# Router products of the last batch moved ahead on TensorE, other PSUM banks, group sums by transposition, and the first weight splits moved into the attention rounds

**Profile.** One profiled execution on the slowest core, in us unless ns is written; L12 is line 12 of the kernel. 1 busy time (PEld: TensorE's weight loads), 2 busy tenths in 40 slices (PEclk: granted clock), 3 DMA queues, 4 the chain that ended last, 5 costly groups with the idle time before them and its releaser, 6 DMA issues.

```text
span 302.8 us, 4135 instructions
## 1 busy us (share of the span) xinstructions
PE 282.9 (93%) x1388; PEld 227.2 (75%) x1388; DVE 193.5 (64%) x449; ACT 136.1 (45%) x241; POOL 76.2 (25%) x83
## 2 busy tenths in 40 slices
PE   8689999999997498799999999999999999999991
PEld 3468778778775387698888888888888888888870
DVE  3779888769789967976573644457864354443441
ACT  4658628538458123746757324332343333432210
POOL 3343632621435807720730000001400000000004
PEclk9999999999999779999999999999999999999998
DMA  6992972953960023220000000000300000000003
GB/s 199 352 374 73 347 256 109 375 212 117 384 228 37 35 88 105 68 74 2 6 4 2 0 0 0 0 0 0 141 0 1 0 0 0 0 0 0 0 0 139
DMA packets 13055, 28.21 MB, mean 93 GB/s; under 512 B 1320, under 2 KB 2088, under 8 KB 12528
## 3 DMA queue, kind: packets, MB, share of 16 engines
q1 hardware_dynamic: 11584, 24.02, 22.0%
q0 software_dynamic: 1456, 4.00, 4.1%
HBM read 21.59 MB, written 6.43 MB: 93 GB/s over the span
## 4 chain that ended last, share of the span: by engine, by line
PE 80%; DVE 8%; DMA 5%; issue 2%; POOL 2%; ACT 2%; POOLq 0%; SPq 0%; DVEq 0%
PE E L936 11%; PE E L938 11%; PE E L937 11%; PE X L936 9%; PE X L937 9%; PE X L938 8%; PE P L938 5%; PE P L937 5%; PE P L936 5%; DMA ctx_raw<-in_ctxT 3%; PE P L962 2%; PE P L969 2%; DMA xrow<-out,id_get 1%; PE X L976 1%; PE T L976 1%
## 5 line engine op out<-in xcount | busy, mean ns | idle before, releaser
L481 ACT ACTIVATE att<-E,b1c 128x512 f32<-128x512 f32 (+2 forms) x38 | 23.5, 620 | 70.7 <-PE E L938 70.6
L389 POOL DMA_INDIRECT out<-xrow,id_put x8 | 8.6, 1070 | 136.5 <-DVE xrow L858 134.6
L474 ACT ACTIVATE w_hi<-w_raw 128x512 fp32r<-128x512 f32 (+1 forms) x38 | 23.6, 628 | 38.5 <-PE P L938 38.1
L816 DVE TENSOR_TENSOR w_lo<-w_raw,w_hi 128x512 fp32r<-128x512 f32 x32 | 22.0, 688 | 17.0 <-ACT w_hi L474 17.0
L936 PE MATMUL X<-attT_hi,xT_hi 128*128 128x512 f32 x64 | 27.1, 423 | 4.0 <-DVE xrow L642 4.0
L320 POOL TENSOR_TENSOR xT_lo<-xT_raw,xT_hi 128x512 fp32r<-128x512 f32 x16 | 20.4, 1291 | 35.3 <-ACT xT_hi L410 35.3
L811 DVE TENSOR_TENSOR w_lo<-w_raw,w_hi 128x512 fp32r<-128x512 f32 x34 | 23.3, 686 | 6.4 <-ACT w_hi L471 6.1
L937 PE MATMUL X<-attT_lo,xT_hi 128*128 128x512 f32 x64 | 25.9, 405 | 0.0
L938 PE MATMUL X<-attT_hi,xT_lo 128*128 128x512 f32 x64 | 25.8, 402 | 0.0
L936 PE MATMUL E<-xT_hi,w_hi 128*128 128x512 f32 x64 | 24.9, 389 | 0.0
L937 PE MATMUL E<-xT_lo,w_hi 128*128 128x512 f32 x64 | 24.9, 389 | 0.0
(11 more groups left out here) (224 smaller groups left out, 701.1 us busy)
## 6 DMA issues: line engine op xcount, KB each, us to landing
xT_raw<-in_xT SPq DMA_DIRECT2D x4, 1024.0 KB, 5.3
xrow<-in_x SPq DMA_DIRECT2D x4, 1024.0 KB, 7.5
w_raw<-in_w1T SPq DMA_DIRECT2D x4, 1024.0 KB, 9.7
w_raw<-in_w2T SPq DMA_DIRECT2D x4, 1024.0 KB, 12.4
out<-xrow SPq DMA_DIRECT2D x16, 256.0 KB, 3.5
ctx_raw<-in_ctxT SPq DMA_DIRECT2D x3, 512.0 KB, 4.5
ctx_raw<-in_ctxT SPq DMA_DIRECT2D x2, 256.0 KB, 3.5
wqk_raw<-in_wqkT SPq DMA_DIRECT2D x1, 256.0 KB, 3.1
```

The source lines that it names most:

```text
L389: pool.indirect_dma_start(out_rows[:, :], bass.IndirectOffsetOnAxis(ap=id_put[:, r:r + 1], axis=0), xg[:, r, :], None, bounds_check=N - 1, ...
L474: act.activation(w2_hi[:, slot], w2_raw[:, bass.ds(f, 1), :].rearrange("p a h -> p (a h)"), ACT.Copy).then_inc(w2_hi_ok, 1)
L481: act.activation(g[:, slot, cols], h_ps[slot][:, cols], ACT.Gelu, bias=b1c[:, bass.ds(f, 1)]).then_inc(gelu_ok, 1)
L816: dve.tensor_tensor(w2_lo[:, slot], w2_raw[:, bass.ds(f, 1), :].rearrange("p a h -> p (a h)"), f32(w2_hi[:, slot]), ALU.subtract).then_inc ...
```

**Timings so far.**

| what | us |
|---|---|
| time, median of 3 | 305.36 (305.34 to 306.07) |
| profiled execution, its own time / span | 304.58 / 302.8 |
| PE busy / idle in 24 to 87 us | 63.0 / 0 |
| PE busy in 87 to 104 us, 104 to 118 us (granted clock 0.95, 0.81) | 11.73 of 17, 13.63 of 14 |
| DVE: past, chunk, first vals, u, su (lines 773, 775, 779, 764, 766) | 0.86, 1.26, 1.30, 0.60, 1.15 |
| last residual row done, first gather starts | 110.4, 113.38 |
| PE in the expert part, 128 to 200 us | 72.0 of 72 |

**Computes.**

```python
# 4 batches of 512 tokens, H = 512; context 512 x 256 a batch; D = 128; all f32
def attention(xn, ctx, Wq, bq, Wk, bk):
    q = ctx @ Wq.T + bq ; k = ctx @ Wk.T + bk
    att = softmax(q @ k.T)                    # 512 x 512 a batch
    return einsum('bln,bmn->blm', xn, att)    # xn @ att.T
x = x + attention(layernorm(x), ctx, ...)
# routed FFN on all 2048 tokens: 8 experts share w1, w2; top 2; capacity 128 an expert
t = layernorm(x)
logits = t @ router_w.T ; probs = softmax(logits) ; top_p, top_i = top_k(probs, 2)
pos  = place of each choice in its expert (running count, first choices first)
keep = pos < 128
h = gelu(t @ w1.T + b1) @ w2.T + b2           # F = 2048, for kept tokens only
x = x + sum over both choices of where(keep, h, 0) * prob
```

**Patch.** Both group sums become four transpositions into a whole PSUM bank (`group_turn`), and DVE adds the four groups with a reduction over a strided view. In the last round PE issues both router products between halves of the last two `x_att` of the batch before, and the transpositions of the attention come behind them, into the energy banks; DVE takes g and both sets of logits sums earlier, and the last residual tile of that batch later. The third and fourth products of the last batch get the banks T1 and E1, so they wait for no residual row; their residual rows come behind the one-hot tiles. Seven weight splits (w1 0 to 3, w2 0 to 2) go into rounds 1 to 3 on ScalarE and GpSimd, with w1 loaded by columns; the GpSimd split of the first expert rows waits for the one-hot tiles.

```diff
@@ -132,7 +130,7 @@
         rt_mv = sb("rt_mv", [E, 2])
         rcw = sb("rcw", [P, HC, GW])
         grw = sb("grw", [P, HC, GW])
-        lg2 = sb("lg2", [P, LT, 2 * E])
+        lg2 = sb("lg2", [P, 2, LT, 2 * E])
         lgt = sb("lgt", [P, LT, E])
         raw = sb("raw", [P, NT, E])
         top = sb("top", [P, NT, 8])
@@ -180,18 +178,23 @@
         w2_slot = lambda s: s if s < W2_SLOTS else s % 2
         HEAD = [EARLY + 2] + [2] * (NB - 1)
 
+        AHEAD_W1, AHEAD_W2 = [[], [0], [1, 2], [3]], [[], [0], [1], [2]]
+
         Eb = [bank("E0"), bank("E1")]
         Tb = [bank("T0"), bank("T1")]
         Xb = [bank("X0"), bank("X1")]
         Pb = [bank("P0"), bank("P1")]
-        G_ps, L_ps = Pb[1][:, 0:LT * E], Pb[1][:, 64:64 + LT * 2 * E]
+        by_group = lambda ps, w: ps[:, :].rearrange("p (t j c) -> p t c j", t=LT, j=GRP)[:, :, 0:w, :]
+        G_ps, L_ps = Pb[0], Pb[1]
         pos_ps = Pb[0][:, 0:2 * E * NT]
         rank_ps, id_ps = Pb[1][:, 400:400 + NT], Pb[1][:, 432:432 + 2 * RT]
 
         energy_bank = lambda b, t: Xb[t - 2] if b == 0 and t >= 2 else Eb[t % 2]
 
         proj_bank = lambda b, i: Tb[i] if b == 1 else Eb[i]
-        attT_bank = Xb + Tb
+
+        attT_bank = lambda b, n: (Xb + Tb)[n] if b < B - 1 else (Eb + Tb)[n]
+        xm_bank = lambda b, t: Xb[t % 2] if b < B - 1 or t < 2 else (Tb[1], Eb[1])[t - 2]
         h_ps, acc = Eb, [Xb[0], Xb[1], Pb[0], Pb[1]]
 
         rows_step = lambda r: r if r < TB else TB + (r - TB) // 2
@@ -202,7 +205,7 @@
         ctx0_in = [sem(f"ctx0_in{c}") for c in range(CC)]
         ctx_in, xT_in = sem("ctx_in"), sem("xT_in")
         x_in = [sem("x_in0"), sem("x_in1")]
-        w_in = sem("w_in")
+        w_in = [sem(f"w_in{i}") for i in range(B)]
         consts, cchain = sem("consts"), sem("cchain")
         wqk_split, ctx_split, xT_split = sem("wqk_split"), sem("ctx_split"), sem("xT_split")
         dve_chain = sem("dve_chain")
@@ -250,8 +253,9 @@
             def load_weights(i):
 
                 q = FT // B
-                sp.dma_start(w1_raw[:, i, :], w1_d[:, i, :]).then_inc(w_in, 16)
-                sp.dma_start(w2_raw[:, i * q:(i + 1) * q, :], w2_d[:, i * q:(i + 1) * q, :]).then_inc(w_in, 16)
+                cols = slice(i * q * P, (i + 1) * q * P)
+                sp.dma_start(w1_raw[:, :, cols], w1_d[:, :, cols]).then_inc(w_in[i], 16)
+                sp.dma_start(w2_raw[:, i * q:(i + 1) * q, :], w2_d[:, i * q:(i + 1) * q, :]).then_inc(w_in[i], 16)
 
             sp.wait_ge(ctx_split, CC)
             sp.dma_start(ctx_raw[:, :, :], ctx_d[1]).then_inc(ctx_in, 16)
@@ -306,8 +310,6 @@
                                pattern=[[-1, P]], channel_multiplier=1)
             pool.memset(scan_keep[:, :, 0:1], 0.0)
             cons(pool.iota(iota_e[:, :], [[1, E]], base=0, channel_multiplier=0, allow_small_or_imprecise_dtypes=True))
-            cons(pool.iota(group_d[:, :, :], [[-GW, GRP], [-1, 2 * E]], base=0, channel_multiplier=1,
-                           allow_small_or_imprecise_dtypes=True))
             pool.engine_nop().then_inc(consts, 1)
 
             def lo_ctx(b):
@@ -327,10 +329,24 @@
                 cons(pool.iota(ap[:, :], [[step_, ap.shape[1]]], base=base, channel_multiplier=mult,
                                allow_small_or_imprecise_dtypes=True))
             pool.engine_nop().then_inc(consts, 1)
+            def early_w1(s):
+                pool.wait_ge(w1_hi_ok, s + 1)
+                pool.tensor_tensor(w1_lo[:, w1_slot(s)], w1_raw[:, :, s * P:(s + 1) * P], f32(w1_hi[:, w1_slot(s)]),
+                                   ALU.subtract).then_inc(early_w1_ok, 1)
+
+            def early_w2(s):
+                pool.wait_ge(w2_hi_ok, s + 1)
+                pool.tensor_tensor(w2_lo[:, w2_slot(s)], w2_raw[:, s, :], f32(w2_hi[:, w2_slot(s)]),
+                                   ALU.subtract).then_inc(early_w2_ok, 1)
+
             for b in range(-1, B - 1):
                 nb = b + 1
                 if nb + 1 < B:
                     lo_ctx(nb + 1)
+                for s in AHEAD_W1[nb]:
+                    early_w1(s)
+                for s in AHEAD_W2[nb]:
+                    early_w2(s)
                 for t in range(LT - 1):
                     lo_xT(nb, t)
                 pool.wait_ge(var_ok, nb + 1)
@@ -341,24 +357,9 @@
                     power(rsf[:, 0:1], vef[:, 0:1], rsf_ok)
 
 
-            def early_w1(s):
-                pool.wait_ge(w1_hi_ok, s + 1)
-                pool.tensor_tensor(w1_lo[:, w1_slot(s)], w1_raw[:, :, s * P:(s + 1) * P], f32(w1_hi[:, w1_slot(s)]),
-                                   ALU.subtract).then_inc(early_w1_ok, 1)
-
-            def early_w2(s):
-                pool.wait_ge(w2_hi_ok, s + 1)
-                pool.tensor_tensor(w2_lo[:, w2_slot(s)], w2_raw[:, s, :], f32(w2_hi[:, w2_slot(s)]),
-                                   ALU.subtract).then_inc(early_w2_ok, 1)
-
-            for s in range(W1_SLOTS):
-                early_w1(s)
-            for s in range(W2_SLOTS):
-                if s == 1:
-                    pool.wait_ge(xgT_hi_ok, 1)
-                    pool.tensor_tensor(xg0_lo, xg0_raw, f32(xg0_hi), ALU.subtract).then_inc(xg0_lo_ok, 1)
-                early_w2(s)
-
+            pool.wait_ge(xgT_hi_ok, 1)
+            pool.wait_ge(hot_ok, 1)
+            pool.tensor_tensor(xg0_lo, xg0_raw, f32(xg0_hi), ALU.subtract).then_inc(xg0_lo_ok, 1)
 
             def gather(r):
                 pool.indirect_dma_start(xg[:, r, :], None, out_rows[:, :],
@@ -415,7 +416,7 @@
 
             def hi_attT(b, t):
                 act.wait_ge(attT_done, LT * b + t + 1)
-                act.activation(attT_hi[:, t, :], attT_bank[t][:, :], ACT.Copy).then_inc(attT_hi_ok, 1)
+                act.activation(attT_hi[:, t, :], attT_bank(b, t)[:, :], ACT.Copy).then_inc(attT_hi_ok, 1)
 
             for c in range(CC):
                 act.wait_ge(ctx0_in[c], 16)
@@ -435,6 +436,13 @@
                 for t in range(LT):
                     act.activation(xrow[:, b % 2, t, :], xrow[:, b % 2, t, :], ACT.Identity,
                                    bias=nmr[:, t:t + 1]).then_inc(xadj_ok, 1)
+
+            def hi_w1(s, f, slot):
+                act.activation(w1_hi[:, slot], w1_raw[:, :, bass.ds(f * P, P)], ACT.Copy).then_inc(w1_hi_ok, 1)
+
+            def hi_w2(s, f, slot):
+                act.activation(w2_hi[:, slot], w2_raw[:, bass.ds(f, 1), :].rearrange("p a h -> p (a h)"),
+                               ACT.Copy).then_inc(w2_hi_ok, 1)
 
             for b in range(-1, B - 1):
                 nb = b + 1
@@ -450,6 +458,12 @@
                     hi_qk(1, 1)
                 if nb >= 1 and not last:
                     hi_ctx(nb + 1)
+                if nb == 1:
+                    act.wait_ge(w_in[0], 32)
+                for s in AHEAD_W1[nb]:
+                    hi_w1(s, s, w1_slot(s))
+                for s in AHEAD_W2[nb]:
+                    hi_w2(s, s, w2_slot(s))
                 hi_xT(nb, 0)
                 act.wait_ge(g1_done, nb + 1)
                 act.activation(g_sb[:, :], Pb[0][:, :], ACT.Copy).then_inc(g1_ok, 1)
@@ -467,13 +481,6 @@
                 hi_xT(nb, 3)
             less_mean(B - 1)
 
-            def hi_w1(s, f, slot):
-                act.activation(w1_hi[:, slot], w1_raw[:, :, bass.ds(f * P, P)], ACT.Copy).then_inc(w1_hi_ok, 1)
-
-            def hi_w2(s, f, slot):
-                act.activation(w2_hi[:, slot], w2_raw[:, bass.ds(f, 1), :].rearrange("p a h -> p (a h)"),
-                               ACT.Copy).then_inc(w2_hi_ok, 1)
-
             def gelu(s, f, slot, cols=slice(0, BLK)):
                 act.wait_ge(l1_done, s + 1)
                 if not isinstance(s, int) or s >= 2:
@@ -496,13 +503,10 @@
                                row_bank(r)[:, :].rearrange("p (k t) -> p k t", k=HC), ACT.Copy).then_inc(xgT_hi_ok, 1)
 
 
-            act.wait_ge(w_in, 16 * 2 * B)
+            for i in range(1, B):
+                act.wait_ge(w_in[i], 32)
             act.wait_ge(b_in, 32)
             norm_rows(0)
-            for s in range(W1_SLOTS):
-                hi_w1(s, hidden(s), w1_slot(s))
-            for s in range(W2_SLOTS):
-                hi_w2(s, s, w2_slot(s))
             act.wait_ge(xgT_done, 1)
             act.activation(xg0_raw, row_bank(0)[:, :].rearrange("p (k t) -> p k t", k=HC), ACT.Copy)
             act.activation(xg0_hi, row_bank(0)[:, :].rearrange("p (k t) -> p k t", k=HC), ACT.Copy).then_inc(xgT_hi_ok, 1)
@@ -593,9 +597,6 @@
                 dve.tensor_tensor(ctx_lo[:, c], ctx_raw[:, c], f32(ctx_hi[:, c]), ALU.subtract).then_inc(ctx_split, 1)
 
             dve.wait_ge(consts, 1)
-            chain(dve.tensor_scalar(group_d[:, :, :], group_d[:, :, :], 0.0, None, ALU.is_equal))
-            chain(dve.tensor_reduce(sel[:, :], group_d[:, :, :].rearrange("p g c -> p c g"), AX.X, ALU.add))
-
             dve.wait_ge(rt_in, 16)
             chain(dve.bn_stats(rt_bn[:, :], rt[:, :]))
             chain(dve.bn_aggr(rt_mv[:, :], rt_bn[:, :]))
```

(67 more changed lines are left out.)

**Estimate beforehand.** PE was taken to set the pace from the second attention round to 87 us, one DVE routing chain from 90 us on. 305.4 - 1.0 (rounds) - 6.5 (routing path) = 297.9 us, range 294.5 to 301.0.

**Outcome.** Change in run time: -2.7%.

The changed kernel takes 298.84 us (median of 4 executions, 296.76 to 304.34) against 305.72 us before (305.34 to 307.08); ratio 0.9732, interval 0.9678 to 0.9786. The ratio leaves out the one slow execution of 304.34 us. On a second chip it took 298.14 us (296.92 to 301.09) against 306.56 us: 0.9691, interval 0.9615 to 0.9768. The predicted 297.9 us lies 0.9 us off.

A forecast was written before the change was run, and what follows sets the result against it.

The forecast's parts named there:

- Stretched operations, 7.4 to 1.9 us, 5.5 us less: Routing chain on DVE: u, su, past, chunk, rrow and two of vals shrink once GpSimd's weight splits move away, 5.5 us less.
- PE saves 2.2 us in the rounds, early splits take 1.2 us back, 1.0 us left: First three rounds: transposes replacing group-sum products save 6 x 0.36 us; wider reductions, weight splits and later rstd cost 1.2 us.
- A bank of its own for the last residual product removes its wait of 4.02 us and the half clock: Fourth residual product: PE neither waits 4.02 us nor falls to half clock afterwards, and DVE's wait of 1.79 us goes.
- Logits 0.3 us later and 0.4 back, the last row at 103.3 us: Last batch: logits start 0.3 us later behind the moved residual tile, regain 0.4; last residual row ends at 103.3, not 110.4.
- The sum: Whole kernel: 305.4 less 1.0 in the rounds and 6.5 of some 7 us on the routing path, 297.9 us.
- GpSimd's split of the first expert rows: Before layer 1: starts only after the one-hots, so only 6.5 of some 7 us earlier were counted.
- The clock: After the last residual product: with its own bank, PE no longer falls to half clock; no separate size given.
- The other side: Stretched DVE times not GpSimd's doing, rounds 1 to 3 each lose over 2 us: near 307 us; slower 0.03.

The follow-up runs named there:

- run 13: Not a label: part of "run 13 times", the kernel before, unedited, in 13 executions on a third chip, 304.93 to 309.48 us.

**Why the prediction was right, and where its terms were not.**

**The main cause.** The kernel became 6.9 us faster (8.4 us on the second chip) mainly because GpSimd no longer splits weights while DVE computes the routing. Before, DVE's small SBUF operations between the counts and the one-hot tiles ran beside 10 us of GpSimd subtractions and were stretched: 0.93 us for a 128x16 operation that takes 0.17 alone. Three things show it. With only the weight splits moved (and w1 loaded by columns), and PE's wait before the expert part filled with five unused matmuls, the kernel took 299.67 us against 305.54 us (ratio 0.9765, interval 0.9655 to 0.9875), near the whole change's 298.14 us against 306.56 (0.9691). With everything but the moved splits, and PE kept busy in its wait, it took 305.86 us, a ratio of 1.0006. With GpSimd given such work again in the changed kernel the operations went back to 0.95 us. On the lock behind it the Trainium skill ("SBUF — State Buffer", Who interferes with whom) says that a VectorE instruction with two SBUF inputs contends with a GpSimd instruction that reads SBUF, the later one being blocked until the first is finished. The traces agree: beside GpSimd operations of 1.28 us the 128x16 tensor_tensor u took 0.60 us before and 0.95 us with the extra work, and the 128x128 chunk 1.26 us; without them they took 0.17 and 0.29 us. By the same section a tensor_reduce never contends, and it took 0.27 us beside GpSimd and 0.28 us without.

**Stretched operations, 7.4 to 1.9 us, 5.5 us less.** Right: u, su, past, chunk, rrow and both vals took 7.38 us before and 1.70 us after, 5.7 us less. The one-hot tiles, which the prediction left out, gave 0.4 us more (3.12 to 2.69 us).

**PE saves 2.2 us in the rounds, early splits take 1.2 us back, 1.0 us left.** Nearly right. From the start of the energies of batch 1 to the last energies of batch 3 it is 53.85 us before (19.70 to 73.55), 53.20 us after, and 51.87 us with the splits kept late: the transpositions bring 2.0 us, the early splits cost 1.3 us, 0.65 us are left. The 1.2 us were a guess without a sum; the wider reductions did take 0.10 and 0.20 us more each (0.27 and 0.41 us where the copies took 0.17 and 0.21). Most of the price is one wait of PE in round 2, 0.90 us for a residual row, with DVE's logits operations stretched there to 1.30 and 1.20 us: the contention was moved, to where it costs less. With the splits moved but the old group sums it cost nothing (53.86 us).

**A bank of its own for the last residual product removes its wait of 4.02 us and the half clock.** This step named the wrong cause. With the old order and banks and only the weight splits moved the wait was gone too: the last residual row ended 7.9 us earlier, of which 5.7 us are the unstretched operations, 0.4 us the one-hot tiles, and 1.8 us DVE's own wait of 1.79 us for that product, which now started in time and at full clock. With the new banks but the splits kept late PE idled 6.63 us for the one-hot tiles instead, and the clock fell all the same. So the wait was a result of the same cause and not a second one.

**Logits 0.3 us later and 0.4 back, the last row at 103.3 us.** The new order costs more than that on this path. From the third energy tile of batch 3 the last residual row ends after 30.35 and 30.20 us in the two profiles of the whole change, and after 28.93 and 29.69 us in the two with only the splits moved (the second with the five unused matmuls, which come later): 0.5 to 1.4 us. The part that both pairs show is the rank product, which PE issues behind the transposition of the first expert rows, whose data depend on the moved residual tile: DVE waits 1.41 and 1.31 us for it, and 0.30 us in both runs with the old order. The last logits start at 17.48 us in both profiles of the change, at 16.75 and 17.42 us in the other two and at 16.76 us before, so how much later the new order makes them isn't settled. The prediction's terms (5.5, less 0.3, and 0.4 and 1.79) also add up to 7.4 us where it used 7.1, and the path gained 6.5. That the last row ended at 103.29 us, as forecast, is luck: 0.6 us of it were gained in the rounds, which the sum counts apart.

**The sum.** The rounds gave 0.7 us, the path from the last energies to the start of the expert head 6.0 us (36.32 to 30.36; the prediction counted 6.5), and the head itself was 0.7 us shorter (17.56 to 16.82 us, a term that the prediction didn't have): 7.4 us in the second chip's profile, where 7.5 were forecast. GpSimd's split of the first expert rows, for which it held back some 0.6 us, makes PE wait 0.59 us.

**The clock.** The prediction said that PE would no longer fall to half clock. In one of eight executions it did (two are profiled, and the mean clocks of the other six, 0.989 and more, leave no room for such a stretch): the granted clock stood at 0.50 (1.2 GHz) from 106.0 to 126.4 us, and that one took 304.34 us, where the other three on its chip took 296.76 to 299.64. This is the risk that the prediction left out, and it is about as large as the gain. Where PE idled 6.6 us before the expert head, with late splits in the new order, the kernel took 313.25 us, and with 29 unused matmuls in that gap 305.86 us; with extra GpSimd work, where PE waited 1.9 and 0.9 us, it took 309.89 us and with 13 unused matmuls 300.42 us (each pair on two chips, 1.0 us apart in the kernel before). Here the idle time of PE is shown to be the cause, as the unused matmuls change nothing else. The head takes 16.8 us at full clock and 23.7 to 25.4 us where it runs at half for all or most of its length. The kernel before had PE at half clock too, from 102.4 to 109.3 us, but a residual product of twelve 512-column matmuls ran there and the clock was back before the head (columns: window, length, busy time and instructions of PE, PE's weight load, DVE, ScalarE and GpSimd, granted clock, DMA share, GB/s):

```profile
104.00:106.00 2.00, 1.63 (x4) 1.37 (x5) 2.00 (x10) 0.00 (x0) 0.72 (x1) 0.50 0.33 131
110.00:112.00 2.00, 2.00 (x20) 2.00 (x20) 1.86 (x12) 0.56 (x2) 0.00 (x0) 1.00 0.33 130
```

The Trainium skill ("TensorE: Matmul & The Clock Gate", What's actually happening) says that the default state is throttled and activity releases the throttle. The unused matmuls, which compute nothing, agree with it; the 20 us at 0.50 with PE shown busy for all of them do not, and there the trace decides.

**The other side.** The prediction's way to no gain was that GpSimd isn't the cause and that the rounds lose over 2 us each. Both halves fell: GpSimd is the cause, and all rounds together lost 1.3 us to the early splits.

**What stays open.** Why the clock falls in some executions behind short waits only. In the execution of 304.34 us PE had waited 0.94 and 0.59 us and had been busy for 2.6 us since when the clock fell; the second profile of the same kernel has waits of 0.80 and 0.59 us in the same places and no fall. With only the weight splits moved three of four executions took 304.9 us or more at a mean clock of 0.964 or less, and the profile has a wait of 0.85 us before layer 1. With five unused matmuls there no execution was as long, but four against four are too few to call the wait the cause. Nor do the runs say why the head became 0.7 us shorter.

**What to carry to other kernels.**

When DVE's small SBUF operations take several times their usual time, look at what GpSimd does beside them before looking at dependencies, and move GpSimd's work to a stretch where DVE reads PSUM or has slack. A wait elsewhere that ends on such a chain (here 4 us of PE) is not a second gain: it goes with the chain, and new banks and order without the moved splits gave a ratio of 1.0006. Before a stretch of short matmuls try keeping PE working even on nothing: where PE had waited 2.7 us or more in all that was worth 7.4 and 9.5 us here, as much as the routing chain itself.

**What the runs showed that wasn't expected.**

- A head made mostly of 128-column products stays at half clock once there, although PE is shown busy all the time: 20.00 of 20 us busy at 0.50 from 106 to 126 us. It had started at full clock, and in another execution of the same kernel it ran at 1.00 with PE 16.98 of 20 us busy.
- 13 useless matmuls made a kernel 9.5 us faster (309.89 to 300.42 us), 29 made another 7.4 us faster (313.25 to 305.86 us).
- One-input operations are stretched too: the f32 to bf16 tensor_scalar of 128x128 took 1.28 us beside GpSimd and 0.28 us without, and the 16 one-hot tiles, which the prediction left out, 5.16 us with the splits kept late against 2.69 us.
- The kernel before, run 13 times on one chip, spread from 304.93 to 309.48 us.
